# The order of work at the entry of the last stage of a fused attention, linear-attention and MLP kernel

**Profiler page.** One profiled execution on the slowest core, in us unless ns is written; L12 is line 12 of the kernel. 1 busy time (PEld: TensorE's weight loads), 2 busy tenths in 40 slices (PEclk: granted clock), 3 DMA queues, 4 the chain that ended last, 5 costly groups with the idle time before them and its releaser, 6 DMA issues.

```text
span 2596.5 us, 111004 instructions
## 1 busy us (share of the span) xinstructions
PE 2459.1 (95%) x45772; PEld 2089.1 (80%) x45772; DVE 2102.8 (81%) x4316; ACT 2139.0 (82%) x3757; POOL 1712.4 (66%) x1714
## 2 busy tenths in 40 slices
PE   3999899989999999889899999999999999999999
PEld 2777667767777777789788989898988889898988
DVE  5899789978998888667787888888888878888885
ACT  2778577867877777566699999999999999999998
POOL 2555455545555555566377777777777777777778
PEclk9999899999999999999899999999999999999999
DMA  4222122212221111344201111111101110100000
GB/s 147 80 85 78 46 94 85 78 55 92 85 71 47 57 57 52 121 126 125 63 33 43 39 43 36 41 43 39 43 33 43 39 42 33 43 29 18 21 18 25
DMA packets 55799, 152.27 MB, mean 59 GB/s; under 512 B 6608, under 2 KB 20944, under 8 KB 55632
## 3 DMA queue, kind: packets, MB, share of 16 engines
q1 hardware_dynamic: 55632, 149.93, 17.7%
HBM read 98.52 MB, written 51.38 MB: 58 GB/s over the span
## 4 chain that ended last, share of the span: by engine, by line
PE 84%; ACT 6%; DVE 6%; issue 3%; POOL 0%; DMA 0%; SPq 0%; DVEq 0%; POOLq 0%; ACTq 0%
PE bank L1281 10%; PE bank L1283 9%; PE bank L1282 9%; PE quad_banks L1281 8%; PE quad_banks L1283 8%; PE quad_banks L1282 8%; PE bank L1349 5%; PE quad_banks L1338 4%; PE bank L1364 3%; PE quad_banks L1442 3%; PE bank L1509 3%; PE bank L1300 3%; PE bank L1442 3%; ACT prob L668 2%; PE bank L1270 2%
## 5 line engine op out<-in xcount | busy, mean ns | idle before, releaser
L608 POOL TENSOR_TENSOR hl<-hf,hh 128x448 fp32r<-128x448 f32 x896 | 1025.3, 1155 | 307.5 <-ACT hf L790 301.3
L789 ACT ACTIVATE hh<-quad_banks,fc1i 128x448 fp32r<-128x448 f32 x896 | 584.9, 653 | 67.2 <-PE quad_banks L1283 61.5
L1164 DVE SCALAR_TENSOR_TENSOR bank<-oring,dw,bank 128x448 f32<-128x448 f32 x896 | 615.1, 686 | 20.0
L790 ACT ACTIVATE hf<-quad_banks,fc1i 128x448 f32<-128x448 f32 x896 | 586.2, 654 | 0.0
L1281 PE MATMUL quad_banks<-t1h,w_hi 128*128 128x448 f32 x896 | 365.8, 408 | 5.6 <-DVE t1l L1183 5.6
L1281 PE MATMUL bank<-hh,w_hi 128*128 128x448 f32 x896 | 328.2, 366 | 0.0
L1283 PE MATMUL bank<-hl,w_hi 128*128 128x448 f32 x896 | 327.9, 366 | 0.0
L1283 PE MATMUL quad_banks<-t1l,w_hi 128*128 128x448 f32 x896 | 327.5, 365 | 0.0
L1282 PE MATMUL bank<-hh,w_lo 128*128 128x448 f32 x896 | 327.3, 365 | 0.0
L1282 PE MATMUL quad_banks<-t1h,w_lo 128*128 128x448 f32 x896 | 326.8, 365 | 0.0
L525 POOL TENSOR_TENSOR xn_lo<-xn,xn_hi 128x512 fp32r<-128x512 f32 x112 | 128.2, 1145 | 185.7 <-ACT xn_hi L646 185.7
(11 more groups left out here) (186 smaller groups left out, 5790.1 us busy)
## 6 DMA issues: line engine op xcount, KB each, us to landing
ximg<-x SPq DMA_DIRECT2D x112, 448.0 KB, 3.4
ximg<-x_in SPq DMA_DIRECT2D x56, 448.0 KB, 3.4
x<-ximg SPq DMA_DIRECT2D x56, 448.0 KB, 2.5
y_out<-yb SPq DMA_DIRECT2D x112, 224.0 KB, 1.9
xs<-x_in SPq DMA_DIRECT2D x42, 448.0 KB, 3.3
wm<-wm_in SPq DMA_DIRECT2D x1, 512.0 KB, 5.5
w1f<-w_in SPq DMA_DIRECT2D x1, 512.0 KB, 8.1
w<-w_in SPq DMA_DIRECT2D x1, 512.0 KB, 9.6
```

Source lines behind the costliest of these rows:

```text
L608: g.tensor_tensor(hl[:, k, :], hf[:, k, :], hh[:, k, :].bitcast(F32), ALU.subtract).then_inc(hl_ready, 1)
L789: a.activation(hh[:, j, :], p, ACT.Gelu, bias=bias)
L790: a.activation(hf[:, j, :], p, ACT.Gelu, bias=bias).then_inc(hf_ready, 1)
L1164: m = d.scalar_tensor_tensor(acc, src, dw[:, k:k + 1], acc, ALU.mult, ALU.add)
```

**Timings so far.**

| what | before |
|---|---|
| median of 3 executions | 2602.05 us (2599.96 to 2605.0) |
| span of the profiled execution | 2596.5 us |
| TensorE (PE) busy | 2459.1 us, 95% |
| VectorE (DVE) busy | 2102.8 us, 81% |
| ScalarE (ACT) busy | 2139.0 us, 82% |
| GpSimd (POOL) busy | 1712.4 us, 66% |
| TensorE's share of the chain that ended last | 84% |
| TensorE busy from 1302 to 1355 us, granted clock | 53.0 of 53 us, 1.00 |
| first block's `attention_out` begins | 1266.94 us |
| load of ScalarE's gelu table | begins 1285.64 us, takes 1.28 us |
| GpSimd at the start of the context stage | clears the ring 1060.78 to 1062.59 us, then forms the first low part |

**Computes.**

```python
x = x + window_attention(group_norm(x))          # _L0_conv_ref(_gn(x), ...)
# then x = x + _L1_conv_ref(_gn(x), ...), which is, with x already normed:
t = x.reshape(b, c, n).transpose(0, 2, 1)
qkv = (t @ Wqkv + bqkv).reshape(b, n, 3, NH, hd).transpose(2, 0, 3, 1, 4)
q, k, v = (qkv[0], qkv[1], qkv[2])
q = jax.nn.relu(q) * scale
k = jax.nn.relu(k)
ctx = jnp.einsum('bhnd,bhne->bhde', k, v)
out = jnp.einsum('bhnd,bhde->bhne', q, ctx)
img = out.transpose(0, 2, 1, 3).reshape(b, n, c).transpose(0, 2, 1).reshape(b, c, h, w)
img = jax.lax.conv_general_dilated(img, dw_w, (1, 1), 'SAME', feature_group_count=c)
img = img + dw_b[None, :, None, None]
out = img.reshape(b, c, n).transpose(0, 2, 1)
out = out @ Wproj + bproj
t = _repbn(t + out, bn1_g, bn1_b, bn1_m, bn1_v, alpha1)
ff = jax.nn.gelu(t @ Wfc1 + bfc1, approximate=False) @ Wfc2 + bfc2
t = _repbn(t + ff, bn2_g, bn2_b, bn2_m, bn2_v, alpha2)
```

**Change tried.** At the entry of the last stage, TensorE applies the contexts to the first two blocks back to back and forms the queries of blocks 2 and 3 after that; the projection of block 0 stands ahead of `attention_out` of block 3. VectorE does the low part of query 2 after the taps of block 0, runs one tap of block 1 (not four) and does so behind `mix` of block 0, and runs the other eight behind `t1_low` and `skip` of block 0. ScalarE reads the rows of blocks 0 and 1 one after the other, and does `t1_high` of block 0 ahead of the last row read. Query 3 now lies in bank 1. One gelu of a single column is put at the start of ScalarE's context stage. The loop itself is the same.

```diff
--- before.py
+++ after.py
@@ -61,6 +61,7 @@
 STRIP_PARTS = ((0, 4 * P), (4 * P, STRIP - 4 * P))
 NP = len(STRIP_PARTS)
 BIAS_BANKS = (0, 1, 7, 0)
+LQ_BANK = (0, 1, 2, 1)
 QW = W + 2
 RING = 4 * BLOCK_ROWS + 2
 KV_CHUNKS = ((0, 2), (2, 2), (4, 2), (6, 1))
@@ -121,6 +122,7 @@
         ycon = sb("ycon", [P, NIMG])
         fc1i = sb("fc1i", [P, NF, NIMG])
         sbc = sb("sbc", [P, 2, P])
+        gwarm = sb("gwarm", [P, 1])
 
         def v(name, n=1):
             k = VEC.index(name)
@@ -739,6 +741,7 @@
                     if ahead and cc % 2 == 1:
                         high_part(*ahead, sp, cc // 2)
 
+            a.activation(gwarm[:], neghalf[:, 0:1], ACT.Gelu)
             for sp in range(2):
                 for k in range(NP):
                     high_part(0, 0, sp, k)
@@ -807,13 +810,14 @@
             act.wait_ge(bias_ready, NIMG)
             q_relu(0, 0, 0, n=0)
             q_relu(1, 0, 1, n=1)
+            for k in range(2):
+                o_read(k, k, prev=False, n=6 + k)
             for k in range(2, 4):
-                o_read(k - 2, k - 2, prev=False, n=4 + k)
-                q_relu(k, 0, k % 2, n=k)
+                q_relu(k, 0, k % 2, n=LQ_BANK[k])
+            dw_high(0)
             o_read(2, 2, n=6)
-            dw_high(0)
+            t1_high(0, 0)
             o_read(3, 3, n=7)
-            t1_high(0, 0)
             act.wait_ge(fc1i_ready, 1)
             block_loop(act, step_d)
 
@@ -1223,19 +1227,20 @@
 
             dve.wait_ge(gpar_ready, 2)
             context_masked(NIMG - 1)
-            for k in range(3):
+            for k in range(2):
                 q_low(k, k % 2, n=k)
             taps(0, 0, 0, NTAP, 0, first=True)
-            q_low(3, 1, n=3)
+            q_low(2, 0, n=LQ_BANK[2])
+            dw_low(0)
+            q_low(3, 1, n=LQ_BANK[3])
             dve.wait_ge(fc1i_mm, 1)
             d.tensor_tensor(fc1i[:], bank[0][:, 0:NF * NIMG].rearrange("p (j i) -> p j i", i=NIMG),
                             fc1b[:].unsqueeze(2).to_broadcast([P, NF, NIMG]), ALU.add).then_inc(fc1i_ready, 1)
-            dw_low(0)
-            taps(1, 1, 0, 4, 0)
             mix(0, 0, 0)
-            taps(1, 1, 4, NTAP, 0)
+            taps(1, 1, 0, 1, 0)
             t1_low(0, 0)
             skip(0, 0, 0, False)
+            taps(1, 1, 1, NTAP, 0)
             block_loop(dve, step_d)
             finish(NB - 1, NIMG - 1, NIMG * STRIPS - 1, 1, True)
 
@@ -1572,15 +1577,16 @@
             lq(0, 0, 0, 0, 0, n=0)
             lq(0, 1, 1, 0, 1, n=1)
             pe.wait_ge(ctxm_ready, NIMG * 3)
-            for k in range(4):
-                if k == 2:
-                    shifted_bias()
-                if k >= 2:
-                    pe.wait_ge(o_ready, k - 1)
-                attention_out(k, 0, k % 2, n=6 + k % 2)
-                if k < 2:
-                    lq(0, k + 2, k + 2, 0, k + 2, n=k + 2)
+            for k in range(2):
+                attention_out(k, 0, k % 2, n=6 + k)
+            for k in range(2, 4):
+                lq(0, k, k, 0, k, n=LQ_BANK[k])
+            shifted_bias()
+            pe.wait_ge(o_ready, 1)
+            attention_out(2, 0, 0, n=6)
             project(0, reuse=False)
+            pe.wait_ge(o_ready, 2)
+            attention_out(3, 0, 1, n=7)
             pe.wait_ge(fc1i_ready, 1)
             pe.wait_ge(o_ready, 4)
             block_loop(pe, step_d)
```

**Effect.** Slower: a run takes 0.76% more time than it did.

The changed kernel takes 2621.45 us (median of 5 runs, 2619.04 to 2623.3) against 2602.05 us before (5 runs, the three of the table among them): ratio 1.0076, 95% interval 1.0064 to 1.0089. It is slower by 19 us, outside the range given.

What follows compares the result with a forecast made beforehand. The prediction took TensorE to set the loop's pace; fc1's 4 us lead would become a pause of about 3 us, the table load would save nothing, and the sum of 0.2 us earlier gave 2601.9 us, range 2598.3 to 2605.0.

Steps and rivals of the forecast that it cites:

- The step that failed: In the loop TensorE sets the pace, so an earlier entry counts only if TensorE's later work also moves forward.
- The entry: Last stage's entry: first fc1 4 us earlier, but first gelu 1.4 us later; in sum 0.2 us earlier.
- The slower rival: Behind the entry's new pause, clock stays 0.50; first dozen matmuls take 0.37 us, not 0.21: 2 us more, 2604 us; slower: 0.05.
- The table load: Context stage: the 1.28 us load previously ran while ScalarE waited for fc1, so moving it saves nothing; first high part delayed harmlessly.

**Why the prediction was wrong.**

**The main cause, which the prediction does not contain.** The change adds a tile of 4 bytes per partition for the result of the early gelu. It moves the tiles allocated behind it by 32 bytes, and the 448-column matmuls of the loop then start every 206.4 ns instead of every 202.6 ns, at a granted clock of 1.00 and with no idle time between them. With the tile alone in the kernel before, unused, the kernel took 2617.36 us against 2598.26 us (ratio 1.0073, 1.0055 to 1.0092). With the whole change but the gelu's result put into an unused column of a tile that was there, it took 2599.51 us against 2598.26 us (ratio 1.000, 0.9988 to 1.0012). That the move is one of 32 bytes is worked out from the allocation; moving three groups of tiles by 32 bytes, one group at a time, cost 0.79% in sum, which fits.

**The step that failed.** The prediction began with "In the loop TensorE sets the pace" and took that pace from the trace of before as a constant. It then summed the entry alone (0.2 us earlier) and let the rest of the kernel stand. The missing term is the loop's pace: predicted 0 us, measured 20.8 us from the first gelu to the last (1302.57 us before, 1323.33 us after). Against it the context stage, whose time was also taken over unchanged, became 4.8 us shorter (205.9 to 201.1 us); with the unused tile alone it became 3.8 us shorter. As an estimate, 54 such matmuls in each of 112 blocks at 3.8 ns more make 23 us.

**The entry.** Foretold: first fc1 about 4 us earlier, first gelu 1.4 us later, the matmul that waits for a gelu 0.2 us earlier, so no gain. Measured against the first query activation of the stage: 4.3 us earlier, 0.9 us later, 0.25 us later. The mechanism held and the sizes came within 0.5 us; the last of the three had the wrong sign. With the change but without the new tile the same stretch took 23.0 us against 22.1 us and the kernel's ratio was 1.000, so the entry's effect is below what the medians can tell apart (0.12% of the time, 3 us). ScalarE's first gelu stands behind `dw_high` of block 1, and that waits for nine taps of block 1, of which the new order moves eight back.

**The slower rival.** Foretold: a pause of TensorE keeps the clock at 0.50 and the matmuls behind it take 0.37 us, 2 us more. The mechanism came, with a pause of 4.65 us where about 3 us were foretold: the granted clock is 0.50 from 1290 to 1294 us, and matmuls start every 0.37 us until 1294.74 us. But ScalarE was busy for all of the 4 us from 1290 to 1294 us, and the matmul that waits for a gelu started only the 0.25 us later given above. The 19 us did not come this way.

**The table load.** Foretold: no gain and no loss. Measured: a load of 1.28 us at 1066.16 us, and with the change at the old addresses the stretch from the last output activation of the attention to the first query of the last stage took 206.0 us against 205.9 us. This held. The Trainium skill, ScalarE: Activation LUTs, What ACT_TABLE_LOAD costs, gives about 1,283 ns for the load and about 1,380 ns for a drain with it, some 2.66 us in all. Both traces agree on the load, 1.28 us. The drain does not show: in the changed kernel the activation ahead of the load ends at 1066.14 us, the load begins at 1066.16 us and the gelu at 1067.45 us, 1.31 us in all, and the measurement decides.

**Which tiles, by one group at a time.** Moving the six operand tiles from `qh` to `t1l` by 32 bytes cost 0.39% (0.25 to 0.53), the matmuls on `t1h` and `t1l` going from 201.9 to 206.1 ns while those on `hh` and `hl` stayed at 203.1. Moving the ring of rows, which VectorE and ScalarE use and TensorE does not, cost 0.28% (0.18 to 0.39) and slowed both kinds, those on `t1h` and `t1l` by 2.0 ns and those on `hh` and `hl` by 0.7 ns, to about 204 ns. Moving `hh`, `hl` and `yb` cost 0.12% (0.03 to 0.22). The first two of these runs also moved the tiles behind their group by 128 bytes. For `hh` and `hl` that is shown to be neutral: in the run that moved `qh` to `t1l` they moved by 128 bytes and their matmuls stayed at 203.1 ns (203.3 before). For `qh` to `t1l`, which moved by 128 bytes with the ring, it is assumed.

**What stays open.** Why the place of a tile changes the rate of TensorE's matmuls is not shown; the runs show that it does. The attention stage of the profiled execution ended 6.5 us later than before. With the tile of 4 bytes alone it ended 2.7 us later than before, and in four kernels with the attention's old addresses 0.5 to 2.2 us later, so more than half of the 6.5 us seems to belong to that one execution. Its cause is open.

**What to carry to other kernels.**

A new tile, however small, is part of a change's cost: put it behind the tiles of the hot loops or into spare columns, and compare the start addresses of the streamed operands before and after. Here 64 bytes of padding, by which the streamed tiles start at multiples of 128 bytes, gave the fastest kernel (2583.43 us against 2598.26 us); the ring of rows and the other tiles moved too, and which of them gave the gain was not separated. When a busy engine with no new waits does fewer instructions in the same time at the same clock, compare the start-to-start distance of its instructions before looking at the order of work.

**What the runs showed of the hardware.**

- The start of TensorE's streamed operands within 128 bytes bears on its pace. Moving the six tiles from `qh` to `t1l` by 32 bytes took the matmuls on `t1h` and `t1l` from 201.9 to 206.1 ns, while those on `hh` and `hl` stayed (203.3 and 203.1). With all tiles behind the new one moved, the 448-column matmuls started every 200.6 ns with the streamed operands at a multiple of 128, every 202.6 ns with them 64 bytes past one and every 206.4 ns at 96 bytes past one, all at a granted clock of 1.00; there the ring moved along. The Trainium skill, SBUF — State Buffer, Operand start alignment, states for legality that an fp32 operand may start at any multiple of 4 bytes; all these starts are such multiples and ran, at three speeds.
- Moving the ring of rows, which TensorE never reads, by 32 bytes slowed its matmuls from 202.6 to 204.0 ns (2606.96 against 2600.39 us). The Trainium skill, SBUF — State Buffer, SBUF: two separate sides, says that TensorE never waits on another engine's SBUF accesses; this run speaks against it, if the 128-byte shift of `qh` to `t1l` in that run is neutral; that the lost time is a wait on those accesses is not shown.
- The effect has both signs in one kernel: the shift of 32 bytes that slows the loop by 1.6% shortens a strip (8 image rows) of the context stage from 3.31 to 3.22 us (medians). There it takes the tiles that TensorE loads as weights (`tsth`, `tstl`) from 96 bytes past a multiple of 128 to a multiple; in the loop it takes the streamed tiles from 64 bytes past one to 96. With 64 bytes of padding `tsth` and `tstl` stood 32 bytes past one, and a strip took 3.29 us. Other tiles moved along, so this fits the first point and does not prove it.
